# Expert weights of a mixture layer scaled and stored as bfloat16 tables ahead of the choice, and fetched with one gather

### What is the reference?

```python
x = x + attn(layernorm(x), W_qkv, W_g, W_proj, decay)   # retention, 8 heads
x = x + ffn(layernorm(x), ...)

def ffn(x, ...):                   # B sequences, S = 4096, D = 1024, H = 64, E = 8 experts
    z = (x - mu) * jax.lax.rsqrt(var + EPS) * ln_g + ln_b
    z_sent = jnp.mean(z, axis=1)   # mean over the whole sequence
    z_bn = (z_sent - bn_mean) * jax.lax.rsqrt(bn_var + EPS) * bn_g + bn_b
    probs = jax.nn.softmax(z_bn @ Wr + br, axis=-1)
    idx = jnp.argmax(probs, axis=-1)          # one expert for each sequence
    gate = jnp.take_along_axis(probs, idx[:, None], axis=1)[:, 0]
    h = jax.nn.relu(jnp.einsum('bsd,bdh->bsh', z, W_down[idx]) + b_down[idx][:, None, :])
    y = jnp.einsum('bsh,bhd->bsd', h, W_up[idx]) + b_up[idx][:, None, :]
    return y * gate[:, None, None]
```

### Which lines change?

During 18 iterations of the loop GpSimd prepares tables in device memory for all 8 experts. For each it loads the down weights, multiplies them by `ln_g` into bfloat16, multiplies them by `ln_b` and folds the products in halves to 64 float32 partial bias sums, and stores both. It casts the up weights to bfloat16 in the load and stores them, and splits the up bias into a high and a low bfloat16 part, each in two rows. After the choice one gather of 128 rows of 3328 bytes fetches all. The gate's factor goes into four rows of the hidden matrix instead of the bias rows. Nine tiles instead of 11 are transposed ahead, and the other two in the later loop.

```diff
-N_PRE = 11
-TY_WITH = {g: tuple(t for t in (2 * g + 7, 2 * g + 8) if t < NT) for g in range(2, 13)}
+N_TB = 18
+N_PRE = 9
+TY_WITH = {g: tuple(t for t in (2 * g + 5, 2 * g + 6) if t < NT) for g in range(2, 14)}
...
+            def table_load(n):
+                if n == 0:
+                    E.wait_ge(S["tg_mm"], 2 * PG.index(1) + 2)
+                else:
+                    E.wait_ge(S["tb_out"], 16 * tb_stored(n))
+                if n < 8:
+                    E.dma_start(out=pre_f, in_=d_wd[n * 128:(n + 1) * 128, :]).then_inc(S["tb_in"], 16)
+                elif n < 16:
+                    E.dma_start(out=pre_u, in_=d_wu[(n - 8) * 128:(n - 7) * 128, :]).then_inc(S["tb_in"], 16)
...
+            def table_store(n):
+                E.wait_ge(S["tb_in"], 16 * (n + 1))
+                if n < 8:
...
+                    E.tensor_tensor(pre_h[:, 0:512].rearrange("p (k n) -> p k n", n=64), wd3, per_row(C_LNG),
+                                    ALU.mult).then_inc(S["tb_m"], 1)
+                    E.wait_ge(S["tb_m"], 6 * n + 1)
+                    E.tensor_tensor(wd3, wd3, per_row(C_LNB), ALU.mult).then_inc(S["tb_m"], 1)
+                    for j, (w, o) in enumerate(((256, 256), (128, 128), (64, 64), (64, 512))):
...
+                    E.dma_start(out=d_tbl[n * 128:(n + 1) * 128, W_H:W_U], in_=pre_h).then_inc(S["tb_out"], 16)
...
                 if i + 1 < NT:
                     ln1(i + 1)
+                if 5 <= i < 5 + N_TB:
+                    table_load(i - 5)
                 if i <= NT:
                     gn(i - 1)
...
                     ln2(i - 2)
+                if 5 <= i < 5 + N_TB:
+                    table_store(i - 5)
...
-            E.indirect_dma_start(out=wd_f, out_offset=None, in_=d_wd,
+            E.indirect_dma_start(out=we, out_offset=None, in_=d_tbl,
                                  in_offset=bass.IndirectOffsetOnAxis(ap=idx[:, 0:1], axis=0)
-                                 ).then_inc(S["wd_in"], 16)
-            E.indirect_dma_start(out=wu_f, out_offset=None, in_=d_wu,
-                                 in_offset=bass.IndirectOffsetOnAxis(ap=idx[0:66, 0:1], axis=0)
-                                 ).then_inc(S["wu_in"], 16)
-
-            E.wait_ge(S["bum"], 2)
+                                 ).then_inc(S["we_in"], 16)
...
             keep_busy(4)
-            E.wait_ge(S["wd_in"], 16)
+            E.wait_ge(S["we_in"], 16)
             E.wait_ge(S["ex"], 1)
-            for k in range(KF):
-                mm = E.matmul(PS[0:64, 32:33], wd_f[:, k * 64:(k + 1) * 64],
-                              cst[:, C_LNB + k:C_LNB + k + 1], start=(k == 0), stop=(k == KF - 1))
-            mm.then_inc(S["b_mm"], 1)
+            E.matmul(PS[0:64, 32:33], we[:, W_B:W_U].bitcast(F32), ones[:, 0:1], start=True, stop=True
+                     ).then_inc(S["b_mm"], 1)
...
                 elif g == 1:
-                    E.wait_ge(S["bsum"], 1)
+                    E.wait_ge(S["gb"], 1)
...
                     m = 2 * t + n
-                    if m < 2:
-                        if m == 1:
-                            keep_busy(4)
-                        E.wait_ge(S["bum"], m + 1)
-                        E.wait_ge(S["wu_bf"], m + 1)
...
+            E.wait_ge(S["gbc"], 1)
+            g, p = sm[64:68, 5:6], slice(64, 68)
+            E.tensor_scalar(sm[p, 6:7], cst[p, C_M:C_M + 1], -0.5, 0.5, ALU.mult, ALU.add).then_inc(S["gm"], 1)
+            E.tensor_copy(sm[p, 7:8].bitcast(BF16)[:, 0:1], g).then_inc(S["ghi"], 1)
...
+            E.tensor_scalar(qT[p, :], ones[p, 0:1].broadcast_to([4, 1024]), sm[p, 9:10], None, ALU.mult
+                            ).then_inc(S["hrow"], 1)
             norm2(19)
             norm2(20)
-            E.wait_ge(S["wd_in"], 16)
-            E.tensor_tensor(wd_bf.rearrange("p (k n) -> p k n", n=64),
...
             E.wait_ge(S["b_mm"], 1)
-            E.tensor_tensor(gb[:, 0:1], PS[0:64, 32:33], wd_f[0:64, 512:513], ALU.add
-                            ).then_inc(S["bsum"], 1)
-            E.wait_ge(S["bsum"], 1)
-            E.wait_ge(S["gbc"], 1)
-            E.tensor_scalar(gb[:, 1:2], gb[:, 0:1], sm[0:64, 5:6], None, ALU.mult).then_inc(S["gb"], 1)
-            E.wait_ge(S["wu_in"], 16)
-            for n in range(2):
...
+            E.tensor_scalar(gb[:, 1:2], PS[0:64, 32:33], sm[0:64, 5:6], None, ALU.mult).then_inc(S["gb"], 1)
...
                 elif t == 6:
-                    E.wait_ge(S["tg_mm"], 2 * PG.index(1) + 2)
+                    E.wait_ge(S["tb_out"], 16 * tb_stored(N_TB))
...
             relu(0)
-            E.wait_ge(S["wu_in"], 16)
-            for n in range(2):
-                c = slice(n * 512, (n + 1) * 512)
-                E.activation(wu_bf[0:64, c], wu_f[0:64, c], AF.Copy).then_inc(S["wu_bf"], 1)
             relu(1)
```

More of the change, by code:

```diff
@@ L74 @@
 Z2_POOL = list(range(21, NT))
+W_H, W_B, W_U, W_N = 0, 512, 640, 1664
 HG = [(0,), (1,)] + [(t, t + 1) for t in range(2, NT, 2)]
 HG_OF = {t: g for g, tiles in enumerate(HG) for t in tiles}
-N_PRE = 11
-TY_WITH = {g: tuple(t for t in (2 * g + 7, 2 * g + 8) if t < NT) for g in range(2, 13)}
+N_TB = 18
+N_PRE = 9
+TY_WITH = {g: tuple(t for t in (2 * g + 5, 2 * g + 6) if t < NT) for g in range(2, 14)}
 def build_nc():
@@ L93, in build_nc @@
     d_cst = nc.dram_tensor("cst_d", [128, C_N], F32, kind="ExternalInput").ap()
-    d_wd = nc.dram_tensor("wd_d", [8 * 128, 513], F32, kind="ExternalInput").ap()
+    d_wd = nc.dram_tensor("wd_d", [8 * 128, 576], F32, kind="ExternalInput").ap()
     d_wu = nc.dram_tensor("wu_d", [8 * 128, 1024], F32, kind="ExternalInput").ap()
+    d_tbl = nc.dram_tensor("tbl", [8 * 128, W_N], BF16, kind="Internal").ap()
     d_xp = nc.dram_tensor("xp", [NT, 128, D], F32, kind="Internal").ap()
@@ L204, in build_nc @@
     NZT = 16
-    hT = [qT[0:66, j * 256:(j + 1) * 256] for j in range(4)]
+    hT = [qT[0:68, j * 256:(j + 1) * 256] for j in range(4)]
     ggT_last = [tabq[:], tabk[:]]
[L207 to L212, removed]
+    we = wp_sb[:, 8:10, :].rearrange("p k n -> p (k n)")[:, 0:W_N]
+    pre_h = ao1[:, 0:640]
+    pre_f = ao1[:, 512:1664].bitcast(F32)
+    pre_u = ao1[:, 0:1024]
+    pre_b = ao1[0:8, 0:1024].bitcast(F32)
+    pre_hl = [ao1[0:8, 1024:1536], ao1[0:8, 1536:2048]]
     PA = [nc.alloc_psum_tensor(f"PA{i}", [128, 512], F32) for i in range(3)]
@@ L229, in build_nc @@
              "z2a", "z2d", "z2p", "zt2", "nsum", "zs0_mm", "zs0", "zs_mm", "c8", "zb0", "zb", "lg_mm", "mx", "nmx",
-             "ex", "sum", "gbc", "oh", "ohm", "imax", "idx", "wd_in", "wu_in", "wd_bf", "wu_bf",
-             "buh", "bum", "b_mm", "bsum", "ones", "wr2", "gb", "hones",
+             "ex", "sum", "gbc", "oh", "ohm", "imax", "idx", "we_in", "tb_in", "tb_m", "tb_out",
+             "b_mm", "ones", "wr2", "gb", "gm", "ghi", "gpart", "gv", "hrow",
              "h_mm", "relu", "y_mm", "y_add", "out_st"]
@@ L275, in ggT_done, with tb_stored @@
         return [("ggT0", 16 * (t - 2)), ("ggT1", 16 * (t - 2))]
+    def tb_stored(n):
+        return n if n <= 16 else 16 + 4 * (n - 16)
     def tab_count(t):
@@ L431, in ln2 @@
                                 ).then_inc(S["a2"], 1)
+            def table_load(n):
[7 more added lines that the diff above has]
+                    E.dma_start(out=pre_u, in_=d_wu[(n - 8) * 128:(n - 7) * 128, :]).then_inc(S["tb_in"], 16)
+                else:
+                    c = slice((n - 16) * 512, (n - 15) * 512)
+                    E.dma_start(out=pre_b, in_=d_wu.rearrange("(e p) n -> e p n", p=128)[:, 64, c]
+                                ).then_inc(S["tb_in"], 16)
@@ new lines, in table_store, with per_row @@
+            def table_store(n):
+                E.wait_ge(S["tb_in"], 16 * (n + 1))
+                if n < 8:
+                    def per_row(c):
+                        return cst[:, c:c + 8].unsqueeze(2).broadcast_to([128, 8, 64])
+                    wd3 = pre_f[:, 0:512].rearrange("p (k n) -> p k n", n=64)
+                    E.tensor_tensor(pre_h[:, 0:512].rearrange("p (k n) -> p k n", n=64), wd3, per_row(C_LNG),
[3 more added lines that the diff above has]
+                    for j, (w, o) in enumerate(((256, 256), (128, 128), (64, 64), (64, 512))):
+                        E.wait_ge(S["tb_m"], 6 * n + 2 + j)
+                        E.tensor_tensor(pre_f[:, 0:w], pre_f[:, 0:w], pre_f[:, o:o + w], ALU.add
+                                        ).then_inc(S["tb_m"], 1)
+                    E.wait_ge(S["tb_m"], 6 * n + 6)
+                    E.dma_start(out=d_tbl[n * 128:(n + 1) * 128, W_H:W_U], in_=pre_h).then_inc(S["tb_out"], 16)
+                elif n < 16:
+                    E.dma_start(out=d_tbl[(n - 8) * 128:(n - 7) * 128, W_U:W_N], in_=pre_u
+                                ).then_inc(S["tb_out"], 16)
+                else:
+                    m = 48 + 2 * (n - 16)
+                    E.tensor_copy(pre_hl[0], pre_b).then_inc(S["tb_m"], 1)
+                    E.wait_ge(S["tb_m"], m + 1)
```

(55 more changed lines are left out.)

### What does the profiler show before the change?

One profiled execution on the slowest core, in us unless ns is written; L12 is line 12 of the kernel. 1 busy time (PEld: TensorE's weight loads), 2 busy tenths in 40 slices (PEclk: granted clock), 3 DMA queues, 4 the chain that ended last, 5 costly groups with the idle time before them and its releaser, 6 DMA issues.

```text
span 1100.8 us, 20054 instructions; the slowest of 8 cores (1093.2 to 1100.8 us)
## 1 busy us (share of the span) xinstructions
PE 1060.4 (96%) x5957; PEld 545.4 (50%) x5957; DVE 737.9 (67%) x1834; ACT 403.8 (37%) x736; POOL 177.1 (16%) x267
## 2 busy tenths in 40 slices
PE   3899998999999999999999999999999999999995
PEld 1355544544445545554444544554445455455773
DVE  3336666667677666666777766666677776667686
ACT  2364423333333333333333333333333333336772
POOL 5001011111111111011111111101111111111140
PEclk9999999999999999999999999999999999999897
DMA  9999532344443333434544333333444443229578
GB/s 193 188 185 169 94 105 77 87 107 106 106 106 89 89 79 84 102 89 106 106 106 104 81 95 81 84 94 98 107 106 106 100 84 96 68 68 324 203 305 308
DMA packets 171815, 134.35 MB, mean 122 GB/s; under 512 B 146110, under 2 KB 146238, under 8 KB 169664
## 3 DMA queue, kind: packets, MB, share of 16 engines
q1 hardware_dynamic: 167904, 112.49, 38.9%
q0 software_dynamic: 3376, 20.46, 10.4%
q10 hardware_dynamic: 432, 0.14, 0.1%
HBM read 82.98 MB, written 31.46 MB: 104 GB/s over the span
## 4 chain that ended last, share of the span: by engine, by line
PE 92%; DMA 4%; DVE 2%; issue 1%; POOL 1%; ACT 0%; DVEq 0%; POOLq 0%; ACTq 0%
PE PA L535 58%; PE PA L555 19%; PE PO L617 2%; PE PO L631 2%; PE PO L620 2%; DMA w_sb<-wqkvg 2%; PE PS L604 1%; DMA wp_sb<-wproj 1%; PE PT L591 1%; PE PA L828 1%; PE PT L565 1%; PE PA L850 1%; PE PO L850 1%; PE PS L828 1%; PE PO L780 0%
## 5 line engine op out<-in xcount | busy, mean ns | idle before, releaser
L535 PE MATMUL PA<-w_sb,zT 128*128 128x512 bf16 x2880 | 671.0, 379 | 4.6 <-ACT zT L1277 2.7
L535 PEld LDWEIGHTS PA<-w_sb,zT 128*128 128x128 bf16 x2880 | 278.4, 98 | 285.5 <-issue 5.4
L555 PE MATMUL PA<-wp_sb,aog 128*128 128x512 bf16 x992 | 221.0, 381 | 2.4 <-DMA wp_sb<-wproj 2.4
L1317 ACT ACTIVATE v_sb<-PA,dneg 128x256 bf16<-128x256 f32 x124 | 58.9, 475 | 329.4 <-PE PA L535 329.4
L1019 DVE TENSOR_TENSOR sT<-PS,mask 128x512 bf16<-128x512 f32 x64 | 44.2, 691 | 165.4 <-PE PS L604 165.3
L555 PEld LDWEIGHTS PA<-wp_sb,aog 128*128 128x128 bf16 x992 | 97.4, 98 | 114.2 <-issue 4.9
L1324 ACT ACTIVATE gate<-PA 128x512 bf16<-128x512 f32 x124 | 74.0, 597 | 141.5 <-PE PA L535 141.4
L947 DVE BATCH_NORM_STATS2 gst<-aog 128x6 f32<-128x256 bf16 x120 | 50.9, 425 | 79.6 <-ACT aog L1335 79.6
L1012 DVE SCALAR_TENSOR_TENSOR U<-U,dc,PO 128x256 bf16<-128x256 bf16 x240 | 99.4, 474 | 2.0 <-PE PO L631 1.7
L1335 ACT ACTIVATE aog<-PO 128x512 bf16<-128x512 f32 x120 | 70.9, 593 | 0.6 <-PE PO L620 0.6
L962 DVE TENSOR_SCALAR aog<-aog,gmv,grs 128x256 bf16<-128x256 bf16 x240 | 64.1, 340 | 2.4 <-POOL grs L421 2.4
(11 more groups left out here) (262 smaller groups left out, 987.1 us busy)
## 6 DMA issues: line engine op xcount, KB each, us to landing
x<-x SPq DMA_DIRECT2D x29, 512.0 KB, 3.9
xp<-x SPq DMA_DIRECT2D x28, 512.0 KB, 2.7
w_sb<-wqkvg POOLq DMA_DIRECT2D x12, 1024.0 KB, 40.4
w_sb<-xp SPq DMA_DIRECT2D x24, 512.0 KB, 12.4
out<-w_sb SPq DMA_DIRECT2D x24, 512.0 KB, 4.4
tabq<-tabs SPq DMA_DIRECT2D x29, 256.0 KB, 3.0
tabk<-tabs SPq DMA_DIRECT2D x29, 256.0 KB, 3.3
wp_sb<-wproj POOLq DMA_DIRECT2D x4, 1024.0 KB, 16.7
```

The costliest lines, as they stand in the source:

```text
L535: mm = E.matmul(PA[n % 3][:], zT_of(t)[:, k * 128:(k + 1) * 128], w_sb[:, nb, k, :], start=(k == 0), stop=(k == KF - 1))
L555: mm = E.matmul(PA[n % 3][:], g, wp_sb[:, vt, h * 512:(h + 1) * 512], start=(vt == 0), stop=(vt == 15))
L1317: E.activation(v_of(t)[:, h * 256:(h + 1) * 256], PA[n % 3][:, 0:256], AF.Copy, scale=dneg[:, h:h + 1])
```

### What were the times without the change?

| | |
|---|---|
| time, median of 3 runs (lowest to highest) | 1100.54 us (1099.81 to 1101.03) |
| span of the profiled execution, core 6, the slowest | 1100.8 us |
| spans of the 8 cores | 1093.2 to 1100.8 us |
| TensorE matmuls busy | 1060.4 us (96%) |
| VectorE busy | 737.9 us (67%) |
| ScalarE busy | 403.8 us (37%) |
| GpSimd busy | 177.1 us (16%) |
| DMA moved | 134.35 MB, mean 122 GB/s |
| idle of TensorE for a semaphore from 200 to 1000 us | none listed |

### Did it help?

New time over old: 1.0026, so close to no change.

The changed kernel takes 1102.41 us (median of 15 runs) where the kernel before takes 1099.91 us (median of 15): a ratio of 1.0026, 95% interval 1.0018 to 1.0033. It is slower by about 2.5 to 3 us. The ratio leaves out runs in which one half of the chip was at a lower clock.

A forecast was written before the change was run, and what follows sets the result against it. The prediction took the chain from expert choice to first output store, then a fixed-rate store drain, to set the end. Mixing 0.1 to 0.5 us gained with a clock drop costing 2 to 3 us gave 1101.0 us, range 1098.8 to 1104.0.

The forecast's parts named there:

- a case with a steady clock: Between expert choice and first output store: first add at 1046.75, third group at 1046.85, 0.1 to 0.5 us gained.
- the second case: TensorE idles around the gather and bias waits, its granted clock drops as before (0.54), adding 2 to 3 us to first stores.
- That the loop would not change: Matmul loop, most of the span: added loads, stores and small GpSimd operations use engines with idle time and do not lengthen it.
- That the end follows the first stores: Output drain: from 1059 us, 16.8 MB drain at a fixed rate, DMA share 0.97 at 350 GB/s.
- That the gather would land about 4.2 us after its issue: Single gather after the expert choice: 426 KB instead of 262 KB, issue at 1038.35 before, landing estimated at 1042.5.
- That the landing would not set the start of the stores: After the gather, TensorE waits for the bias scaling: 0.1 to 0.5 us gained, not the 2 us the landing would allow.
- That the bias scaling would end 7.4 us after the start of the index instruction: VectorE queue: small operations and fill to 1042.9, two normalizations of 1.54 us together to 1044.4, bias scaling to 1044.7.
- The step behind it: TensorE after the bias scaling at 1044.7: hidden matmuls 0.55 us, five fillers 1.1 us, output matmul 1046.4, first add 1046.75.
- That the clock might fall: TensorE idle about 1040.9 to 1042.5 and 1043.2 to 1044.7: a clock drop would put 2 to 3 us onto first stores.
- That the two moved transposes cost 0.9 us, largely hidden: Later output loop: two transposes moved there cost 0.9 us of TensorE time, largely hidden behind the stores.

### Why was the prediction right or wrong?

**The main cause.** The time rose by 0.26% (1102.41 against 1099.91 us) because the hidden layer's bias scaling on VectorE, one 0.2 us instruction, came too late, and TensorE stood still for it, 2.71 us on core 0; then TensorE's clock was down for some microseconds more. The scaling was queued behind a new fill and two normalizations of later tiles, and the normalizations ran at half speed because GpSimd now worked beside them. With the bias scaling put ahead of the two normalizations and nothing else changed, the kernel took 1098.90 us, 0.9998 (0.9988 to 1.0007) of the time before. With only GpSimd held back until the bias scaling is done, it took 1101.22 us (1.0009).

**The direction and the range.** The prediction gave 1101.0 us, from 1098.8 to 1104.0, and held "within 0.2%" the likeliest (0.58) and slower by over 0.2% less likely (0.30). The range holds the time; the likeliest class was missed, by little. That 1101.0 came close is in part luck. It was a mix of a case with a steady clock, a little under the time before, and one that put 2 to 3 us on top, about 1102 to 1103 us. The measured 1102.41 us looks like the second case, but some 1.5 us of the delay of the first add came from slow normalizations that neither case had.

**That the loop would not change: right.** The tables add about 8 MB of traffic (134.35 to 142.22 MB) and 67 us of GpSimd work (177.1 to 244.1 us), and core 0 leaves the loop at 1022.40 and 1022.39 us.

**That the end follows the first stores: right.** From the first output add to the end the cores take 53.4 to 54.2 us on average, in both kernels and in four variants of the changed one. The 54.1 us of the changed kernel, 0.6 more than before, are the low clock between the first two pairs of adds: with fillers in TensorE's waits it was 53.4 us.

**That the gather would land about 4.2 us after its issue: right.** It was listed with 4.1 us on core 0 (4.1 to 4.4 over the cores), against 3.5 us for the first, smaller one before. That the landing would not set the start of the stores was right too, since TensorE waited again behind it, for the bias. Up to the first hidden group the removed work gave almost nothing back: it starts 5.96 us after the index instead of 6.14.

**That the bias scaling would end 7.4 us after the start of the index instruction: the step that failed.** It ended 8.9 us after it on core 0 (1041.27 less 1032.38), 9.0 us on average. The order was foreseen and everything ahead of the normalizations was sized well: they start 5.59 us after the index on core 0, where 5.65 was forecast. But the two normalizations were entered with 1.54 us as measured before, and took 3.07 us on average over the cores. The deleted wait for the scaled bias rows had also kept GpSimd away: before, GpSimd's normalizations started only behind them. In the diff that line looks like a restraint removed. With GpSimd made to wait for the bias scaling, the two took 1.53 us and the first add came 2.53 us sooner.
The step behind it was short too: 2.05 us were forecast from the bias scaling to the first add. They were 2.6 us on average with the clock kept up by fillers and 4.1 us in the changed kernel.
The Trainium skill, page GPSIMD Engine Reference, section 8 (Key points), says that GpSimd shares its SBUF interfaces with VectorE and that it contends with VectorE instructions in a two-port mode or with two inputs in SBUF. By that rule, the trace agrees: the two took 3.19 us on core 0 beside GpSimd and 1.54 us alone, and GpSimd's instructions 1.44 instead of 1.19 us.
The Trainium skill, page VectorE: DVE Perf Modes, section "Mode 2×_2P — use both read ports for one tensor", says that only operations with a single tensor source, in SBUF, use that mode. The output adds, which read PSUM and SBUF, took 1.29 us for two with GpSimd at work and without it, which fits.

**That the clock might fall: right as one of two cases, and it was the one that came; its price was set too high.** The prediction put 2 to 3 us onto the first stores for it. It took the price from a stretch of the kernel before at a clock of 0.54 in which TensorE was busy throughout, so that stretch gave the level and not what leads to it. After TensorE had been busy for 0.81 of 3 us, the granted clock was 0.50 from 1041 to 1044 us and 0.52 to 1047.5, the level of 1.2 GHz against 2.4. With fillers in both waits it was 1.00 on all cores, the first add came 1.4 us sooner and the end 2.1 us sooner, and the time was 1100.92 us.
The page TensorE: Matmul & The Clock Gate of the Trainium skill, section "What's actually happening", describes these two levels, throttled by default and released by activity; the rows agree, with 0.50 and 1.00. It adds that the transition point differs from run to run; with 11 tiles transposed ahead, the waits for the bias were 2.1 to 2.7 us, and the clock from 1038 to 1048 us was 1.00 on cores 0 and 3 (waits of 2.64 and 2.39 us) and 0.66 to 0.83 on the other six.

**That the two moved transposes cost 0.9 us, largely hidden: right, as far as one execution shows.** With them moved back the mean distance from the loop's end to the end was shorter by 0.31 us, and the kernel was no faster (1102.57 us).

**What stays open.** With the bias scaling ahead of the two normalizations, the first add comes 9.49 us after the index, against 9.81 before: the tables save 0.3 us there, not the 2 us that the gather's landing would allow, and the times do not tell the two kernels apart (0.9998, 0.9988 to 1.0007). What ends last there differs by core. On three cores the add follows the two normalizations at once, and these still take 2.5 to 2.8 us beside GpSimd. On the other five VectorE waits 0.36 to 1.76 us for the output matmul, most where the clock fell. Bias scaling first and GpSimd held back were not tried together.

### What carries over to other kernels?

When a diff deletes a wait together with the work it belonged to, ask what else that wait held back, and price the neighbours at the speed they have with company, not at the one in the trace before. A tiny instruction that another engine waits for belongs ahead of bulk work in the queue of an in-order engine: here one such move was worth about 3 us (1102.41 to 1098.90 us, in ratios to before 1.0026 to 0.9998). Compare cores that reach the place of the change at the same time, for the slowest cores of two profiles can hide a difference (1100.8 and 1100.7 us here, with medians 2.5 us apart).

### What did the runs show of the hardware?

Normalizations of 128x1024 elements from float32 to bfloat16 took about 0.8 us each on VectorE alone and, on seven of the eight cores of the changed kernel, about 1.6 us each beside the same operation on GpSimd, which itself slowed only from 1.19 to about 1.44 us. The loss can also fall on GpSimd. With the bias scaling ahead of the normalizations, two cores show VectorE's pair at full speed and one GpSimd operation at 2.3 us instead of 1.2. On core 1:

```profile
1040.03 1.54 DVE L1104 TENSOR_SCALAR rt<-w_sb,a_t,na_t 128x1024 bf16<-128x1024 f32 x2
1040.17 2.30 POOL L571 TENSOR_SCALAR kr<-wp_sb,a_t,na_t 128x1024 bf16<-128x1024 f32 x1 [0.17 <-POOL ao L571]
```

VectorE's pair started 0.14 us ahead here, and 0.16 us ahead on core 6, where the GpSimd operation took 2.28 us. The 4x1024 fill took 0.74 us on all 8 cores with GpSimd held back, and 0.74 to 1.62 us in the changed kernel, where GpSimd ran beside it.
